# Chunk 7's keys projected ahead of chunk 6's scores, and half of the first subtraction moved from VectorE to GpSimd, in an attention-and-convolution kernel

## The chip, the core and the metric

The kernel runs on one core of one Trainium2 chip. The metric is the device time of one execution in microseconds (us); times below are those of the whole kernel unless a row says otherwise.

## What is computed

For each of four images x (256 channels, 64x64 pixels, so 4096 positions) the reference computes single-head attention over the positions and a 1x1 convolution of the attention's output joined with x:

```python
q = einsum('oc,bcn->bon', Wq, xf) + bq      # 32 channels
k = einsum('oc,bcn->bon', Wk, xf) + bk      # 32 channels
v = einsum('oc,bcn->bon', Wv, xf) + bv      # 256 channels
att = softmax(einsum('bdi,bdj->bij', q, k) / sqrt(32), axis=-1)   # 4096 x 4096 per image
out = gamma * einsum('bcj,bij->bci', v, att)
fused = einsum('oc,bchw->bohw', Wf, concatenate([out, x], axis=1)) + bf
```

## The kernel before

Every engine has its own hand-written program, and semaphores tie them together; there is no scheduler, so the order of the source lines is the order on the engine. An image is worked in two stages.

**Project.** The positions come in 8 chunks of 512. For each chunk TensorE makes keys and queries (`project_kq`, six matmuls into the bank `ps_p[:, 0]`), the values (`project_values`, into `ps_o`) and the two halves of the convolution of x (`convolve`). Each product is split into a high and a low part to keep precision, so an operand x has a `hi` tile, written by ScalarE (`split_x`), and a `lo` tile, written by VectorE (`split_x`, L623, which signals `x_split`). ScalarE takes keys and queries out of PSUM (`kq_hi`, L493 and L496), VectorE writes their low parts (`kq_lo`, L729 and L733, which signal `k_out` and `q_out`). In the same way the values go out by `values_out` (L508) and `values_lo` (L740, which signals `v_free`).

While an image is projected, the scores of its first block of 256 queries against the keys made so far are computed as well: a "quad" is 512 keys, so quad c belongs to chunk c. Such an `early_scores(q)` is four matmuls into two of the four `ps_s` banks on TensorE (L298), two copies to `raw` on ScalarE (L481, `raw_done`) and two running maxima on VectorE (L636, `fold_scores`, `max_done`), one per half of a quad. After quad 7 VectorE reduces the maxima across partitions in nine short instructions that each wait for the last (L641 to L671); the end of L671 signals `m_done`. It then subtracts the maxima from the two halves of quad 0 in place (`subtract_first`, L677), signals each half (`sub0_half`, `sub0_done`), and only then runs the two `values_lo` of chunk 7. ScalarE makes the exponentials of the two halves (L522, L525), and the same exponentials again in one piece into `ps_p` (L566), from which VectorE makes the low part (`split_p`, L682, `lo_done`). GpSimd subtracts for all later quads (`subtract_top`, L824).

**Attend.** 16 blocks of 256 queries, each with 8 quads. For a quad TensorE multiplies the exponentials with the values (`lead`: high part, `trail`: low part, L404) and makes the scores of 12 quads ahead (L396). For the first quad of an image the lead is `lead_first`: it starts with the first half of the quad after `hi0_half` and, tile by tile, `v_free`, and goes on to the second half after `hi_done`. Its trail waits for `lo_done`.

Image 0 is projected first; a loop of three passes then attends image b and projects image b + 1; image 3 is attended behind the loop. So the passage from project to attend happens four times: at the loop's entry, at its back edge (twice) and at its exit.

Of the kernel before, what the change touches and what calls it, by code (L numbers as in the profile page):

```python
# [6 lines left out]
ALU = mybir.AluOpType  # L7
# [3 lines left out]
P = 128  # L11
# [3 lines left out]
def attention_conv(nc, x, wkqT, wv, wf1T, wf2T, vectors, out):  # L15
# [7 lines left out]
    I = 256  # L23
    BLOCKS = N // I
# [3 lines left out]
    STEPS = BLOCKS * QUADS  # L28
# [29 lines left out]
    with ExitStack() as ctx:  # L58
# [3 lines left out]
        def sem(name):  # L62
            return ctx.enter_context(nc.semaphore(name))
# [5 lines left out]
        raw = sb("raw", [P, SLOTS, JQ, I], F32)  # L69
# [9 lines left out]
        top_m = sb("top_m", [P, OUTS, I], F32)  # L79
# [50 lines left out]
        top_j_done, top_t_done, top_group_done = sem("top_j_done"), sem("top_t_done"), sem("top_group_done")  # L130
        half_over, half_done, quarter_over = sem("half_over"), sem("half_done"), sem("quarter_over")
        quarter_done, half_filled, top_all_done = sem("quarter_done"), sem("half_filled"), sem("top_all_done")
        m_done, sub0_half, sub0_done, hi0_half = sem("m_done"), sem("sub0_half"), sem("sub0_done"), sem("hi0_half")
        sub_done, hi_done, p_done, lo_done, pv_done = (
            sem("sub_done"), sem("hi_done"), sem("p_done"), sem("lo_done"), sem("pv_done"))
        o_half_ready = sem("o_half_ready")
# [116 lines left out]
        def _(pe):  # L253
# [48 lines left out]
            def project(b, c, first):  # L302
                C = snap(pe, b * CHUNKS + c)
# [28 lines left out]
                def early_scores(q):  # L332
                    scores(b * HALVES, MADE[q], q % QUADS, q // QUADS)
# [38 lines left out]
                if c in BETWEEN:  # L372
                    early_scores(BETWEEN[c])
                if c == CHUNKS - 2:
                    early_scores(c)
                    project_kq(c + 1, C + 1)
                pe.wait_ge(conv_done, C * 2 + 1)
                convolve(ps_p[:, 1], 1)
                if c < CHUNKS - 2:
# [86 lines left out]
        def _(act):  # L466
# [17 lines left out]
            def project(b, c, first):  # L484
                C = snap(act, b * CHUNKS + c)
                start = first and c == 0
                finishing = not first and c == 0
                last_chunk = c == CHUNKS - 1

                def kq_hi(c, C):  # L490

                    act.wait_ge(kq_ready, C + 1)
                    nc.scalar.activation(keys[0:2 * CK, span(c)], ps_p[0:2 * CK, 0], ACT.Identity,  # L493
                                         bias=bkkqq[0:2 * CK]).then_inc(k_hi_done, 1)
                    for to in (0, 2 * CK):
                        last = nc.scalar.activation(queries[to:to + CK, span(c)], ps_p[2 * CK:R3, 0], ACT.Identity,  # L496
                                                    bias=bkkqq[2 * CK:R3])
                    last.then_inc(q_hi_done, 1)

                def conv_out(src, ot, C=C):  # L500
                    act.wait_ge(conv_ready, C * 2 + (ot + 1))
                    if not start:
                        act.wait_ge(conv_stored[ot], C * 16)
                    nc.scalar.activation(conv_st[:, ot], src, ACT.Identity, bias=bias[:, ot:ot + 1]).then_inc(conv_done, 1)  # L504

                def values_out(h):
                    act.wait_ge(v_ready, C * 2 + (h + 1))
                    nc.scalar.activation(val_hi[:, c * JC + 2 * h:c * JC + 2 * h + 2, 0:C_IN],  # L508
                                         ps_o[:, h].rearrange("p (j c) -> p j c", j=2), ACT.Copy).then_inc(v_hi_done, 1)

                def early_scores(q):
                    keep_scores(b * HALVES, MADE[q], q)

                if last_chunk:
                    early_scores(c)
                    conv_out(ps_p[:, 1], 1, C - 1)
                    values_out(0)
                    values_out(1)
                    conv_out(ps_p[:, 0], 0)
                    conv_out(ps_p[:, 1], 1)  # L520
                    act.wait_ge(sub0_half, b + 1)
                    nc.scalar.activation(hi[:, 0, 0:2 * I], raw[:, 0, 0:2].rearrange("p j i -> p (j i)"), ACT.Exp,  # L522
                                         scale=SCALE).then_inc(hi0_half, 1)
                    act.wait_ge(sub0_done, b + 1)
                    nc.scalar.activation(hi[:, 0, 2 * I:4 * I], raw[:, 0, 2:4].rearrange("p j i -> p (j i)"), ACT.Exp,  # L525
                                         scale=SCALE).then_inc(hi_done, 1)
                    act.wait_ge(conv_done, C * 2 + 2)
                    exponential(b * STEPS, 0, 0)
                    return
                if start:  # L530
                    split_x(0, 0)
                    act.wait_ge(wf2_loaded, 16)
                    nc.scalar.activation(wf2_hi[:], wf2_raw, ACT.Copy).then_inc(wf2_hi_done, 1)
                    act.wait_ge(vec_loaded, 16)
                    act.wait_ge(bkq_spread, 1)
                kq_hi(c, C)
                if start:
                    act.wait_ge(wvf_ready, 1)
                    nc.scalar.activation(wvf_hi[:], ps_o[:, :, 0:C_IN], ACT.Copy, scale=gam).then_inc(wvf_hi_done, 1)
                    act.wait_ge(wvf_split, 1)  # L540
                if finishing:
                    act.wait_ge(pv_done, b * STEPS)
                elif not start:
                    act.wait_ge(conv_ready, C * 2)
                split_x(b, c + 1)
                values_out(0)
                conv_out(ps_p[:, 1], 0)
                values_out(1)
                if c in BETWEEN:
                    early_scores(BETWEEN[c])  # L550
                if c == CHUNKS - 2:
                    early_scores(c)
                    kq_hi(c + 1, C + 1)
                else:
                    conv_out(ps_p[:, 1], 1)
                    early_scores(c)
# [40 lines left out]
        def _(dve):  # L597
# [73 lines left out]
                nc.vector.transpose(top_m[:, r], top_all[:].unsqueeze(2).broadcast_to((P, I // 32, 32))).then_inc(m_done, 1)  # L671

            def subtract_first(B):
                dve.wait_ge(m_done, B + 1)
                for half, done in enumerate((sub0_half, sub0_done)):
                    two = raw[:, 0, 2 * half:2 * half + 2]
                    nc.vector.tensor_tensor(two, two, top_m[:, 0].unsqueeze(1).broadcast_to((P, 2, I)),  # L677
                                            ALU.subtract).then_inc(done, 1)

            def split_p(Q, t):  # L680
                dve.wait_ge(p_done, Q + (t + 1))
# [39 lines left out]
            def project(b, c, first):  # L721
# [21 lines left out]
                def early_scores(q):  # L743
                    fold_scores(b * HALVES, MADE[q], None if q % QUADS == 0 else q // QUADS, q // QUADS)
# [24 lines left out]
                values_lo(1)  # L769
                if c in BETWEEN:  # L770
                    early_scores(BETWEEN[c])
                early_scores(c)
                if c == CHUNKS - 2:
                    kq_lo(c + 1, C + 1)

            def attend(b, n, r, last_image):
                B = snap(dve, b * BLOCKS + n)
# [39 lines left out]
        def _(pool):  # L817
# [18 lines left out]
            def project(b, c, first):  # L836
                if c == 0 and not first:
                    finish_image(b)
                if c == CHUNKS - 1:
                    pool.wait_ge(sub0_done, b + 1)  # L840

                    pool.sem_inc(sub_done, 1)
                    subtract_top(0, 1)

            def attend(b, n, r, last_image):
# [49 lines left out]
```

## Time and profile before

| | |
|---|---|
| time, median of 3 runs | 1976.95 us (1976.67 to 1977.15) |
| the profiled execution's own time | 1977.79 us |
| its span in the trace | 1976.0 us |
| TensorE matmul busy | 1958.5 us (99%) |
| VectorE busy | 1677.9 us (85%) |
| ScalarE busy | 1731.2 us (88%) |
| GpSimd busy | 1288.6 us (65%) |
| TensorE granted clock | 1.0 of full speed on the span's mean |

The time is the device time of an execution; the span runs from the first to the last instruction of the core. Engine names in rows: PE is TensorE's matmul, PEld its weight load, DVE is VectorE, ACT is ScalarE, POOL is GpSimd. L12 is line 12 of the kernel before.

### The profile page before, as it was taken

The page shows a single profiled execution, that of the slowest core. Times are in us where ns is not written, and L with a number is a line of the kernel's source. Part 1 is how long each engine was busy: PE and PEld are TensorE (multiplying, and loading weights), DVE is VectorE, ACT ScalarE, POOL GpSimd, SP SyncE. Part 2 cuts the span into 40 slices and gives each one's busy share as a digit, 9 for nine tenths or more (in the row PEclk, how much of TensorE's full clock was granted, in tenths as well). Part 3 has the DMA queues.
Part 4 walks back from the last instruction along what each step waited for, and adds up shares of the span by engine and source line. Part 5 has one row for each costly group of instructions (what it writes and reads, how often), then busy time and mean ns, then how long its engine had stood idle before and what let it go on. Part 6 is the DMA issues. An engine that isn't in the chain of part 4 may idle for free.

```text
span 1976.0 us, 46307 instructions
## 1 busy us (share of the span) xinstructions
PE 1958.5 (99%) x15720; PEld 1925.2 (97%) x15720; DVE 1677.9 (85%) x2676; ACT 1731.2 (88%) x2313; POOL 1288.6 (65%) x577
## 2 busy tenths in 40 slices
PE   9999999999999999999999999999999999999999
PEld 8899999999889999999988999999998999999998
DVE  6888988887788889988678888889867888888896
ACT  7899999997888999999788999999978899999996
POOL 0477777778047777777705777777760677777775
PEclk9999999999999999999999999999999999999999
DMA  4311111110321111111032111111104111111111
GB/s 138 89 20 18 18 21 21 21 18 16 117 79 23 18 18 18 21 21 22 12 124 72 23 22 17 17 19 21 22 12 134 39 23 22 21 16 17 20 22 17
DMA packets 297815, 69.69 MB, mean 35 GB/s; under 512 B 280528, under 2 KB 281296, under 8 KB 297680
## 3 DMA queue, kind: packets, MB, share of 16 engines
q1 hardware_dynamic: 296864, 67.90, 15.9%
q8 instruction: 67, 1.10, 0.2%
q14 instruction: 68, 0.56, 0.1%
q10 hardware_dynamic: 816, 0.13, 0.0%
HBM read 34.41 MB, written 33.55 MB: 34 GB/s over the span
## 4 chain that ended last, share of the span: by engine, by line
PE 93%; DVE 3%; ACT 2%; issue 2%; DMA 0%; POOL 0%; SPq 0%; ACTq 0%; DVEq 0%; POOLq 0%
PE ps_o L404 73%; PE ps_s L396 11%; PE ps_p L281 5%; PE ps_o L281 3%; PE ps_s L298 1%; DVE top L636 1%; ACT queries L496 1%; ACT hi L475 0%; DMA raw<-wf1T 0%; ACT raw L481 0%; ACT hi L559 0%; DVE val_lo L740 0%; DVE lo L682 0%; ACT ps_p L566 0%; ACT val_hi L508 0%
## 5 line engine op out<-in xcount | busy, mean ns | idle before, releaser
L824 POOL TENSOR_TENSOR raw<-raw,top_m 128x1024 f32<-128x1024 f32 x508 | 1209.1, 2415 | 498.3 <-DVE raw L677 258.3
L682 DVE TENSOR_TENSOR lo<-ps_p,hi 128x1024 fp32r<-128x1024 f32 x512 | 622.5, 1216 | 159.8 <-ACT ps_p L566 153.1
L636 DVE TENSOR_TENSOR top<-ps_s,top 128x512 f32<-128x512 f32 x960 | 658.4, 686 | 58.4 <-ACT raw L481 10.1
L559 ACT ACTIVATE hi<-raw 128x1024 fp32r<-128x1024 f32 x508 | 539.6, 1062 | 146.5 <-PE ps_o L404 137.3
L404 PE MATMUL ps_o<-val_hi,hi 128*128 128x258 f32 x4096 | 660.8, 283 | 5.8 <-DVE val_lo L740 5.6
L404 PE MATMUL ps_o<-val_lo,hi 128*128 128x256 f32 x4096 | 653.3, 281 | 0.0
L404 PE MATMUL ps_o<-val_hi,lo 128*128 128x258 f32 x4096 | 599.3, 284 | 0.2
L481 ACT ACTIVATE raw<-ps_s 128x512 f32<-128x512 f32 x1024 | 553.6, 594 | 28.6 <-PE ps_s L396 1.9
L404 PEld LDWEIGHTS ps_o<-val_hi,hi 128*128 128x128 f32 x4096 | 563.0, 189 | 7.8 <-DVE val_lo L740 5.4
L404 PEld LDWEIGHTS ps_o<-val_lo,hi 128*128 128x128 f32 x4096 | 560.5, 189 | 0.0
L404 PEld LDWEIGHTS ps_o<-val_hi,lo 128*128 128x128 f32 x4096 | 538.5, 190 | 1.3 <-DVE lo L682 0.6
L566 ACT ACTIVATE ps_p<-raw 128x1024 f32<-128x1024 f32 x512 | 518.3, 1012 | 8.2 <-DVE lo L682 5.6
L396 PE MATMUL ps_s<-queries,keys 96*128 (+1 forms) x1856 | 298.2, 283 | 0.0
L396 PEld LDWEIGHTS ps_s<-queries,keys 96*128 96x128 f32 x1856 | 255.5, 191 | 0.0
L830 POOL TENSOR_TENSOR result<-o_turn,result 128x512 f32<-128x512 f32 x63 | 81.6, 1296 | 174.7 <-DVE o_turn L700 174.7
L281 PE MATMUL ps_o<-wvf_hi,hi 128*128 128x256 f32 x256 | 71.8, 280 | 0.2 <-DVE bias L617 0.2
L281 PE MATMUL ps_o<-wvf_lo,hi 128*128 128x256 f32 x256 | 71.7, 280 | 0.0
L281 PE MATMUL ps_o<-wvf_hi,lo 128*128 128x256 f32 x256 | 71.7, 280 | 0.0
L694 DVE TENSOR_SCALAR o_norm<-ps_o,inv 128x256 f32<-128x256 f32 x128 | 61.9, 483 | 4.6
L504 ACT ACTIVATE conv_st<-ps_p,bias 128x512 f32<-128x512 f32 x64 | 43.9, 686 | 21.2 <-PE ps_p L281 21.1
L281 PE MATMUL ps_p<-hi,wf_hi 128*128 128x512 f32 x128 | 51.7, 404 | 2.3 <-ACT conv_st L504 2.3
L281 PEld LDWEIGHTS ps_o<-wvf_hi,hi 128*128 128x128 f32 x256 | 48.1, 188 | 3.0 <-DVE bias L617 0.6
(64 smaller groups left out, 1020.6 us busy)
## 6 DMA issues: line engine op xcount, KB each, us to landing
xf<-x SPq DMA_DIRECT2D x32, 512.0 KB, 3.8
conv_d<-conv_st SPq DMA_DIRECT2D x64, 256.0 KB, 2.1
result<-conv_d SPq DMA_DIRECT2D x512, 32.0 KB, 1.9
out<-result SPq DMA_DIRECT2D x510, 32.0 KB, 1.6
raw<-wf2T SPq DMA_DIRECT2D x1, 256.0 KB, 5.3
raw<-wv SPq DMA_DIRECT2D x1, 256.0 KB, 4.0
raw<-wf1T SPq DMA_DIRECT2D x1, 256.0 KB, 5.6
raw<-wkqT ACTq DMA_DIRECT2D x1, 64.0 KB, 2.3
```

The lines of the kernel that those rows point to most:

```text
L281: last = nc.tensor.matmul(dst, a(k), b(k), start=(i == 0), stop=(i == len(terms) - 1))
L396: last = nc.tensor.matmul(ps_s[:, (2 * a + half) % BANKS, jl], keys[:, j * P:(j + 1) * P], queries[:, bass.ds((n + a // QUADS) * I, I)], s ...
L404: last = nc.tensor.matmul(ps_o[:, i, 0:width], p[:, t % 2, jl * I + i * P:jl * I + (i + 1) * P], v[:, j, 0:width], start=opens and jl == 0 ...
L481: nc.scalar.activation(raw[:, slot, 2 * half:2 * half + 2], ps_s[:, (2 * made + half) % BANKS], ACT.Copy).then_inc(raw_done, 1)
L504: nc.scalar.activation(conv_st[:, ot], src, ACT.Identity, bias=bias[:, ot:ot + 1]).then_inc(conv_done, 1)
L559: nc.scalar.activation(hi[:, t % 2], raw[:, slot].rearrange("p j i -> p (j i)"), ACT.Exp, scale=SCALE).then_inc(hi_done, 1)
L566: nc.scalar.activation(ps_p[:].rearrange("p h n -> p (h n)"), raw[:, slot].rearrange("p j i -> p (j i)"), ACT.Exp, scale=SCALE).then_inc(p ...
L636: nc.vector.tensor_tensor(top[:, new], scores, top[:, new if half else old], ALU.max).then_inc(max_done, 1)
L682: nc.vector.tensor_tensor(lo[:, t % 2], ps_p[:].rearrange("p h n -> p (h n)"), hi[:, t % 2].bitcast(F32), ALU.subtract).then_inc(lo_done, 1)
L694: nc.vector.tensor_scalar(o_norm[:, i], ps_o[:, i, 0:C_IN], inv[:, i:i + 1], None, ALU.mult).then_inc(o_scaled, 1)
L824: nc.gpsimd.tensor_tensor(raw[:, slot], raw[:, slot], top_m[:, r].unsqueeze(1).broadcast_to((P, JQ, I)), ALU.subtract).then_inc(sub_done, 1)
L830: nc.gpsimd.tensor_tensor(result[:, r], o_turn[:].rearrange("p c i q -> p c (i q)"), result[:, r], ALU.add).then_inc(finished, 1)
```

## The change

Two edits, each on several engines.

1. In chunk 6, TensorE, ScalarE and VectorE now handle the keys and queries of chunk 7 ahead of the scores of quad 6; before they stood behind them.
2. In the last chunk VectorE subtracts from the first half of quad 0 alone. GpSimd waits for `m_done`, subtracts from the second half, and signals `sub_done` at its end, for which ScalarE's second exponential (L525) now waits. The semaphore `sub0_done` is gone; before, GpSimd waited for it and passed `sub_done` on without work of its own.

```diff
 # TensorE, project()
                 if c == CHUNKS - 2:
+                    project_kq(c + 1, C + 1)
                     early_scores(c)
-                    project_kq(c + 1, C + 1)
 # ScalarE, project()
-                    act.wait_ge(sub0_done, b + 1)
+                    act.wait_ge(sub_done, b * STEPS + 1)
...
                 if c == CHUNKS - 2:
+                    kq_hi(c + 1, C + 1)
                     early_scores(c)
-                    kq_hi(c + 1, C + 1)
 # VectorE, subtract_first() and project()
                 dve.wait_ge(m_done, B + 1)
-                for half, done in enumerate((sub0_half, sub0_done)):
-                    two = raw[:, 0, 2 * half:2 * half + 2]
-                    nc.vector.tensor_tensor(two, two, top_m[:, 0].unsqueeze(1).broadcast_to((P, 2, I)),
-                                            ALU.subtract).then_inc(done, 1)
+                two = raw[:, 0, 0:2]
+                nc.vector.tensor_tensor(two, two, top_m[:, 0].unsqueeze(1).broadcast_to((P, 2, I)),
+                                        ALU.subtract).then_inc(sub0_half, 1)
...
-                early_scores(c)
                 if c == CHUNKS - 2:
                     kq_lo(c + 1, C + 1)
+                early_scores(c)
 # GpSimd, project()
                 if c == CHUNKS - 1:
-                    pool.wait_ge(sub0_done, b + 1)
-
-                    pool.sem_inc(sub_done, 1)
+                    pool.wait_ge(m_done, b * BLOCKS + 1)
+                    two = raw[:, 0, 2:4]
+                    nc.gpsimd.tensor_tensor(two, two, top_m[:, 0].unsqueeze(1).broadcast_to((P, 2, I)),
+                                            ALU.subtract).then_inc(sub_done, 1)
                     subtract_top(0, 1)
```

What stands on VectorE from chunk 6's split of x to the first exponential's low part, of image 0 (L623 and L740 close chunk 6's values, L636 are the running maxima, L729 and L733 the low parts of chunk 7's keys and queries):

```order
 L623 TENSOR_TENSOR lo<-xf,hi 128x1024 [waits x_hi_done]
 L740 TENSOR_TENSOR val_lo<-ps_o,val_hi 128x512 [waits v_hi_done] x2
-L636 TENSOR_TENSOR top<-ps_s,top 128x512 [waits max_done,raw_done] x2
-L729 SCALAR_TENSOR_TENSOR keys<-ps_p,bkkqq,keys 32x512 [waits k_hi_done]
-L733 SCALAR_TENSOR_TENSOR queries<-ps_p,bkkqq,queries 32x512 [waits q_hi_done]
-L636 TENSOR_TENSOR top<-ps_s,top 128x512 [waits max_done,raw_done] x2
+L729 SCALAR_TENSOR_TENSOR keys<-ps_p,bkkqq,keys 32x512 [waits k_hi_done]
+L733 SCALAR_TENSOR_TENSOR queries<-ps_p,bkkqq,queries 32x512 [waits q_hi_done]
+L636 TENSOR_TENSOR top<-ps_s,top 128x512 [waits max_done,raw_done] x4
 L641 TENSOR_TENSOR top_j<-top 128x256 [waits max_done]
```

The maxima of quad 6 now stand behind the low parts of chunk 7's keys and queries, directly ahead of those of quad 7.

On TensorE, at the end of chunk 6 of image 0 (L281 with `wkq` is `project_kq` of chunk 7, L298 the scores of quad 6, L281 with `wf` the convolution):

```order
-L298 MATMUL ps_s<-queries,keys 128x256 [waits max_done,q_out,k_out]
-L298 MATMUL ps_s<-queries,keys 128x256
-L298 MATMUL ps_s<-queries,keys 128x256 [waits max_done]
-L298 MATMUL ps_s<-queries,keys 128x256
-L281 MATMUL ps_p<-hi,wkq_hi 128x512 [waits x_split]
+L281 MATMUL ps_p<-hi,wkq_hi 128x512 [waits x_split,q_out,k_out]
 L281 MATMUL ps_p<-lo,wkq_hi 128x512
 L281 MATMUL ps_p<-hi,wkq_lo 128x512
```

The wait for `x_split` now comes four score matmuls sooner; the scores follow behind the six matmuls of `project_kq`.

On GpSimd, at the end of chunk 7 of images 1 to 3 (L830 is the last addition of the image before):

```order
 L830 TENSOR_TENSOR result<-o_turn,result 128x512 [waits conv_loaded0]
 L840 REGISTER_ALU
-L824 TENSOR_TENSOR raw<-raw,top_m 128x1024 [waits sub0_done]
+L842 TENSOR_TENSOR raw<-raw,top_m 128x512 [waits m_done]
+L824 TENSOR_TENSOR raw<-raw,top_m 128x1024
 L170 REGISTER_ALU
```

A subtraction of half a quad stands ahead of quad 1's, and the wait is for the maxima themselves.

## Rows read from the trace of the kernel before

**Rows 1.** Page, busy times: engine, busy us, share of the span, instructions.
```profile
PE 1958.5 (99%) x15720; PEld 1925.2 (97%) x15720; DVE 1677.9 (85%) x2676; ACT 1731.2 (88%) x2313; POOL 1288.6 (65%) x577
```

**Rows 2.** Timeline, TensorE, image 1's passage: start, us, engine, line, operation [idle <-releaser].
```profile
554.48 0.46 PE L281 MATMUL ps_p<-hi,wkq_hi 128*128 128x512 f32 x1
...
557.13 0.39 PE L281 MATMUL ps_p<-hi,wf_lo 128*128 128x512 f32 x1
558.00 0.76 PE L298 MATMUL ps_s<-queries,keys 96*128 96x256 f32 x4 [0.48 <-DVE keys L729]
...
565.75 0.50 PE L404 MATMUL ps_o<-val_hi,hi 128*128 128x258 f32 x2 [1.37 <-DVE val_lo L740]
...
568.38 1.22 PE L404 MATMUL ps_o<-val_hi,lo 128*128 128x258 f32 x8
569.50 0.74 PE L404 MATMUL ps_o<-val_hi,hi 128*128 128x258 f32 x4
```

**Rows 3.** Timeline, VectorE, the same passage.
```profile
553.16 1.23 DVE L623 TENSOR_TENSOR lo<-xf,hi 128x1024 fp32r<-128x1024 f32 x1 [0.34 <-ACT hi L475]
...
555.62 1.48 DVE L636 TENSOR_TENSOR top<-ps_s,top 128x512 f32<-128x512 f32 x2
...
558.27 0.75 DVE L733 SCALAR_TENSOR_TENSOR queries<-ps_p,bkkqq,queries 32x512 fp32r<-32x512 f32 x1 [0.39 <-ACT queries L496]
559.17 1.49 DVE L636 TENSOR_TENSOR top<-ps_s,top 128x512 f32<-128x512 f32 x2 [0.15 <-ACT raw L481]
...
563.25 0.45 DVE L671 STREAM_TRANSPOSE top_m<-top_all 128x256 f32<-128x256 f32 x1
563.73 1.29 DVE L677 TENSOR_TENSOR raw<-raw,top_m 128x512 f32<-128x512 f32 x2
564.94 1.28 DVE L740 TENSOR_TENSOR val_lo<-ps_o,val_hi 128x512 fp32r<-128x512 f32 x2
567.10 1.23 DVE L682 TENSOR_TENSOR lo<-ps_p,hi 128x1024 fp32r<-128x1024 f32 x1 [0.87 <-ACT ps_p L566]
```

**Rows 4.** Timeline, ScalarE, the same passage.
```profile
556.15 0.68 ACT L493 ACTIVATE keys<-ps_p,bkkqq 64x512 fp32r<-64x512 f32 x1 [0.36 <-PE ps_p L281]
556.86 1.37 ACT L496 ACTIVATE queries<-ps_p,bkkqq 32x512 fp32r<-32x512 f32 x2
558.54 1.09 ACT L481 ACTIVATE raw<-ps_s 128x512 f32<-128x512 f32 x2 [0.31 <-PE ps_s L298]
...
565.00 0.62 ACT L522 ACTIVATE hi<-raw 128x512 fp32r<-128x512 f32 x1
...
566.04 1.02 ACT L566 ACTIVATE ps_p<-raw 128x1024 f32<-128x1024 f32 x1
568.39 1.06 ACT L559 ACTIVATE hi<-raw 128x1024 fp32r<-128x1024 f32 x1 [1.33 <-POOL raw L824]
```

**Rows 5.** Timeline, VectorE's L671 and GpSimd's L824 behind it, second block of image 1.
```profile
585.19 0.45 DVE L671 STREAM_TRANSPOSE top_m<-top_all 128x256 f32<-128x256 f32 x1
...
585.72 2.42 POOL L824 TENSOR_TENSOR raw<-raw,top_m 128x1024 f32<-128x1024 f32 x1 [3.93 <-DVE top_m L671]
```

**Rows 6.** Timeline, GpSimd then VectorE, third block of image 1.
```profile
602.67 1.29 POOL L830 TENSOR_TENSOR result<-o_turn,result 128x512 f32<-128x512 f32 x1 [2.71 <-DVE o_turn L700]
603.92 4.78 POOL L824 TENSOR_TENSOR raw<-raw,top_m 128x1024 f32<-128x1024 f32 x2
...
608.23 0.75 DVE L641 TENSOR_TENSOR top_j<-top 128x256 f32<-128x256 f32 x1
```

**Rows 7.** Instructions of L641: count, shortest/median/longest ns, first and last start.
```profile
L641 DVE TENSOR_TENSOR top_j<-top x64: 424/425/1160, 70.4 to 1938.1; 128x256 f32<-128x256 f32 x64
```

**Rows 8.** Timeline, ScalarE's L559 in image 0, then image 2.
```profile
77.39 1.06 ACT L559 ACTIVATE hi<-raw 128x1024 fp32r<-128x1024 f32 x1 [0.61 <-POOL raw L824]
...
1058.86 1.06 ACT L559 ACTIVATE hi<-raw 128x1024 fp32r<-128x1024 f32 x1 [1.63 <-issue]
```

**Rows 9.** Waits of the whole kernel: who waited for whom, total us, times, longest.
```profile
PE ps_o L404 <- DVE val_lo L740: 5.6, 4, 1.4
```

More of the change, by code:

```diff
@@ L132, in attention_conv @@
         quarter_done, half_filled, top_all_done = sem("quarter_done"), sem("half_filled"), sem("top_all_done")
-        m_done, sub0_half, sub0_done, hi0_half = sem("m_done"), sem("sub0_half"), sem("sub0_done"), sem("hi0_half")
+        m_done, sub0_half, hi0_half = sem("m_done"), sem("sub0_half"), sem("hi0_half")
         sub_done, hi_done, p_done, lo_done, pv_done = (
```

## The prediction

> **What bounds the kernel now.** I read the busy times first: TensorE is busy for 1958.5 us, 99% of the span, the next engine for 88% [rows 1]. So what counts is where TensorE stands still, and for whom. The view of waits answers that: its largest named wait is at L404 and comes four times, 5.6 us in all [rows 9], once for each image: the start of `lead_first`. Then I read the passage of image 1 engine by engine; its copies in the other images have the same durations within some 0.1 us, but for one row that I come to.
>
> TensorE stops twice in it [rows 2]. The last convolution matmul of chunk 6 starts at 557.13 and such matmuls follow each other at some 0.24, so quad 7's scores could start at 557.37; they start at 558.00, held for the low part of chunk 7's keys. Then `lead_first` starts at 565.75 after 1.37 of idle.
>
> What ends that second stop is a chain on VectorE [rows 3]: maxima of quad 7 from 559.17 to 560.66, the nine instructions that end with L671 at 563.70 (call this T: `m_done`), the two subtractions, then the two `values_lo` from 564.94, the first of which ends at about 565.6. ScalarE's L522 (565.00 to 565.62) ends at the same moment [rows 4]. A second chain, L522, L525, L566, L682, ends at 568.33 and TensorE's trail starts at 568.38 [rows 2 to 4]: lead and scores are just covered. Behind the trail TensorE is the bound for the whole image. So whatever delays the trail is paid in full, four times, and what makes TensorE early ahead of 565.75 is lost in the stop.
>
> **Edit 1, the keys first.** On TensorE `project_kq(7)` needs `x_split`, which is L623's end, 553.16 + 1.23 = 554.39 [rows 3]; in the trace it starts at 554.48 [rows 2]. Before, quad 6's scores filled the time up to there. Put in front, it still can't start before 554.48: a new stop of about 0.5 in place of cover, and not one row of the keys comes earlier. ScalarE's L493 stays at 556.15 and the queries end at 558.23 [rows 4]. VectorE's key part no longer stands behind L636 (555.62 to 557.10) and can go at 556.87 rather than 557.13, so `k_out` comes 0.26 sooner. TensorE then does the scores of quad 6 and the convolution, and reaches quad 7's scores at about 557.85, unheld: 0.3 ahead of before when it gets to the values. That is the edit's gain, and it ends in the stop before `lead_first`.
>
> The price is on VectorE. L733 waits for the queries of ScalarE and still ends at 559.02 [rows 3]. The maxima of quad 6, before done in a stretch in which VectorE had nothing else (555.62 to 557.10), now stand behind it, directly ahead of quad 7's. A pair of L636 takes 1.49 and its two halves of 0.69 are 0.11 apart, so two pairs take 1.49 + 0.11 + 1.49 = 3.09: from 559.05 to 562.14 instead of 560.66. ScalarE is no longer the limit: its four L481 run from 558.25 in two pairs of 1.09 [rows 4] and the last ends at 560.4, while VectorE comes to it at 561.4. So T slips by **1.48**, to 565.18.
>
> **Edit 2, GpSimd's half.** VectorE's part is one subtraction, T + 0.03 to T + 0.72 (0.69 of the pair's 1.29 [rows 3]). Then L522 runs from T + 0.75 to T + 1.37, and `lead_first` starts 0.13 behind its end as before: T + 1.50 = 566.68. The first `values_lo` is now at T + 0.63 to T + 1.3, no longer last; the edit takes 0.6 off that path. `lead_first` is thus 0.93 late, not 1.48, and with its scores (at most 2.63, the distance from 565.75 to 568.38 [rows 2]) it would be over at 569.3.
>
> The other half decides the trail. GpSimd starts 0.08 behind L671's end [rows 5], at T + 0.08. The trace of before has no such subtraction of 128x512; L830 with that many elements takes 1.29, with 1.25 from its start to the next one's [rows 6], and half of L824's 2.42 is 1.21. I take 1.3. Alone it would end at T + 1.38, hardly behind L522's room on ScalarE (T + 1.27).
>
> But it reads SBUF twice while VectorE's subtraction of the first half, also with both inputs in SBUF, runs from T + 0.03. L641 is such a VectorE instruction: it takes 425 ns in the median and up to 1160 [rows 7]. The row at 608.23 shows why: it took 0.75, to 608.98, and GpSimd's pair of L824 had run from 603.92 to 608.70 [rows 6]; VectorE did its 0.42 only once GpSimd was nearly through. So the two exclude each other, and here VectorE is the first by about 0.05. I charge GpSimd with VectorE's 0.69 less what its own start hides, 0.55 to 0.65: the half ends at about T + 1.95 = 567.1, against T + 1.32 for VectorE's own.
>
> The Trainium skill ("SBUF — State Buffer", section "Who interferes with whom") states this as a rule: a VectorE instruction with two SBUF inputs and a GpSimd instruction that reads SBUF hold a shared port pair exclusively, and whoever comes second blocks. It speaks against moving this half to run beside the other; without it the sum below would be 2.2 us smaller.
>
> From there durations of [rows 3, 4]: L525 at 567.13, L566 0.52 later at 567.65, end 568.67, L682 568.71 to 569.94, trail at 569.99. Before it was 568.38: **1.6 late**. Lead and scores (569.3) are covered by that. GpSimd's next, quad 1's subtraction, ends at 567.1 + 2.4 = 569.5, so L559 can be over at 570.6, before the trail's end plus one step, 569.99 + 1.1 = 571.1. No cost there in images 0 and 3.
>
> In images 1 and 2 L559 starts 1.33 and 1.63 after L566's end, where GpSimd had been ready before (565.21 + 2.4 = 567.6; the releaser named in the row is wrong) [rows 4, 8]; in image 0 it is 0.61. The difference is the loop's back edge on ScalarE. It ends at 568.39, which is 3.2 after ScalarE had passed its last wait. If it counts from L566 it moves by 1.6, if from the passed wait (565.1, now 567.1) by 2.0, and the first matmul of quad 1, which in image 1 starts 0.05 behind L559's end [rows 2], goes with it. I take 1.8 for these two. The Trainium skill ("Runtime: NRT & Kernel Launch", "Instruction fetch mechanics") has it that a taken branch to a page not at hand stalls for a fetch; the trace agrees in so far as only the two taken edges show it.
>
> **Sum.** 1.6 + 1.8 + 1.8 + 1.6 = **6.8 us** more. Against the profiled execution's own 1977.79 that is 1984.6; this execution lies 0.84 above the median of the runs, so for the median 1976.95 I give **1983.7**. What a measurement of this kernel can tell from no change is about 0.2%, 3.95 us.
>
> **Rivals.**
> - *GpSimd isn't blocked* (the maxima are broadcast from a small tile, and VectorE's reads may be over before GpSimd's begin). The half ends at T + 1.38, L525 at 566.6, trail at 569.45: 1.07 late in images 0 and 3, 1.1 to 1.5 in the others. Sum 4.3 to 5.1 us, 1981.3 to 1982.0.
> - *GpSimd gets to read first*: the lead of VectorE is only 0.05 [rows 3, 5]. Then the half that everything waits for is blocked for over 1 us: sub0_half at T + 1.9, L522 to T + 2.6, L566 from T + 3.0, trail at T + 5.35 = 570.5, 2.15 late: 8.6 us, 1985.6. Against it: VectorE's instruction starts within the 0.03 usual behind its own signal.
> - *The maxima don't slip, and the gains count*: not slower. It needs T late by less than about 0.5, the room that `values_lo` leaves VectorE. Then `k_out`'s stop is gone, TensorE and ScalarE are 0.3 early up to the last convolution, L522 starts at 564.7, and each passage gains 0.3: 1.2 us, 1975.8, within what can't be told. It would take the queries' low part (L733) 1 us sooner, which nothing in the rows offers: ScalarE is bound to 554.48.
> - *TensorE's wait of 0.5 at 554.0 adds to the rest.* It can't: 557.85 is still ahead of 558.00.
>
> **How the numbers follow.** Forecast (exclusive reads, VectorE first, 6.0 to 7.6 us) 0.55; unblocked 0.2; GpSimd first 0.1; maxima not late 0.08, of which a gain over 0.2% would need more than 1 us per passage from stops that are 2.3 in all (0.63, 0.13 in slower scores, 1.5): 0.03; a mixture below 4 us, T late by 1 only because folds of four run closer together, 0.07. Range: unblocked at its lower side to GpSimd first, 1980.8 to 1986.2. Slower by over 0.2%: 0.85; within: 0.12; faster: 0.03.
>
> **What the profile after would show.** TensorE's first `project_kq(7)` matmul still 1.3 after L623's start, with an idle of 0.5 ahead of it; no stop ahead of quad 7's scores; four L636 in a row behind L733 and L671 about 1.5 later relative to L623 (before: 10.1 apart, after: 11.6); the half on GpSimd either 1.3 long or, if blocked, 1.8 to 2.0; the idle ahead of `lead_first` grown from 1.4 to 2.6, and from its start to the trail 3.3 instead of 2.6. The forecast fails if L733 comes sooner, if L636 in a row are faster than 0.8 each, or if the second half is ready before T + 1.4.

## The result, and the profile after

The changed kernel takes 1984.41 us, median of 6 runs (1984.29 to 1985.68), against 1976.88 for the kernel before on the same chip (1976.35 to 1977.29): ratio 1.0039, 95% interval 1.0029 to 1.0049. It is 7.5 us slower; 1983.7 was forecast. The profiled execution's own time is 1984.38, its span 1982.6.

The page's busy times for the changed kernel, to set beside [rows 1]:

```profile
PE 1960.9 (99%) x15720; PEld 1929.3 (97%) x15720; DVE 1675.8 (85%) x2672; ACT 1731.4 (87%) x2313; POOL 1295.2 (65%) x581
```

TensorE's work is the same; the difference is in its stops. The view of waits shows them, with the four at L404 now waiting for L522 and twice as long as in [rows 9]:

```profile
PE ps_o L404 <- ACT hi L522: 10.6, 4, 2.9
```

The timeline of VectorE in image 1's passage, to set beside [rows 3] (the whole trace lies 1.27 later here, mostly since image 0's passage was longer):

```profile
554.43 1.23 DVE L623 TENSOR_TENSOR lo<-xf,hi 128x1024 fp32r<-128x1024 f32 x1 [0.34 <-ACT hi L475]
...
558.13 0.74 DVE L729 SCALAR_TENSOR_TENSOR keys<-ps_p,bkkqq,keys 32x512 fp32r<-32x512 f32 x1 [1.15 <-ACT keys L493]
559.53 0.75 DVE L733 SCALAR_TENSOR_TENSOR queries<-ps_p,bkkqq,queries 32x512 fp32r<-32x512 f32 x1 [0.66 <-ACT queries L496]
560.31 3.08 DVE L636 TENSOR_TENSOR top<-ps_s,top 128x512 f32<-128x512 f32 x4
...
565.99 0.45 DVE L671 STREAM_TRANSPOSE top_m<-top_all 128x256 f32<-128x256 f32 x1
566.47 0.69 DVE L677 TENSOR_TENSOR raw<-raw,top_m 128x512 f32<-128x512 f32 x1
...
569.90 1.22 DVE L682 TENSOR_TENSOR lo<-ps_p,hi 128x1024 fp32r<-128x1024 f32 x1 [1.55 <-ACT ps_p L566]
```

L671 starts 11.56 behind L623 instead of 10.09 (the chain from L641 to L671 is ten instructions in either kernel, not nine, and equally long); the four maxima stand in one row of 3.08, and in front of them VectorE now idles for 1.15 where it took quad 6's maxima before.

ScalarE and GpSimd in the same passage, to set beside [rows 4, 5]:

```profile
566.90 0.69 ACT L504 ACTIVATE conv_st<-ps_p,bias 128x512 f32<-128x512 f32 x1 [2.14 <-DMA conv_d<-conv_st]
567.49 0.62 ACT L522 ACTIVATE hi<-raw 128x512 fp32r<-128x512 f32 x1
568.32 0.63 ACT L525 ACTIVATE hi<-raw 128x512 fp32r<-128x512 f32 x1 [0.21 <-POOL raw L842]
568.86 1.01 ACT L566 ACTIVATE ps_p<-raw 128x1024 f32<-128x1024 f32 x1
571.23 1.06 ACT L559 ACTIVATE hi<-raw 128x1024 fp32r<-128x1024 f32 x1 [1.36 <-POOL raw L824]
...
566.51 1.78 POOL L842 TENSOR_TENSOR raw<-raw,top_m 128x512 f32<-128x512 f32 x1 [61.61 <-DVE top_m L671]
```

GpSimd's half takes 1.78 in all four passages and ScalarE waits for it. L504 here shows something not foreseen: the last convolution's copy waited 2.14 for the store of chunk 6's second half, whose own copy ScalarE now makes later. In image 1 that pushed L522 by 0.3; it isn't what held the trail.

TensorE in the same passage, to set beside [rows 2]:

```profile
555.72 0.50 PE L281 MATMUL ps_p<-hi,wkq_hi 128*128 128x512 f32 x1 [0.30 <-DVE lo L623]
...
559.10 0.64 PE L298 MATMUL ps_s<-queries,keys 96*128 96x256 f32 x4
...
568.24 0.50 PE L404 MATMUL ps_o<-val_hi,hi 128*128 128x258 f32 x2 [2.89 <-ACT hi L522]
...
571.18 1.23 PE L404 MATMUL ps_o<-val_hi,lo 128*128 128x258 f32 x8 [0.31 <-DVE lo L682]
572.35 0.75 PE L404 MATMUL ps_o<-val_hi,hi 128*128 128x258 f32 x4
```

From L623's start to the first matmul of quad 1 this passage takes 17.92 (572.35 - 554.43), before 16.34 (569.50 - 553.16 in [rows 2, 3]). The same difference of starts in all four passages:

| image | before | after | more |
|---|---|---|---|
| 0 | 16.18 | 17.87 | 1.69 |
| 1 | 16.34 | 17.92 | 1.58 |
| 2 | 16.65 | 18.57 | 1.92 |
| 3 | 16.26 | 18.51 | 2.25 |

The sum, 7.44, is nearly the whole change of the medians (7.53). (The two profiled spans differ by 6.6. Of the rest 0.6 lies ahead of the first passage, where image 0's L623 starts at 62.40 instead of 62.98; over all the profiled runs that start lies between 61.97 and 62.98, so no gain of the change can be read from it.)

Images 2 and 3 hold a term that no step of the prediction had. The windows view of the changed kernel in image 2 (columns: stretch, its length, busy time and count of PE, PEld, DVE, ACT, POOL, granted clock, DMA share, GB/s):

```profile
1061.00:1062.00 1.00, 1.00 (x9) 1.00 (x8) 0.18 (x1) 0.79 (x1) 1.00 (x1) 0.71 0.09 29
1062.00:1063.00 1.00, 1.00 (x6) 1.00 (x6) 1.00 (x1) 0.00 (x0) 1.00 (x2) 0.50 0.03 8
1063.00:1064.00 1.00, 1.00 (x7) 1.00 (x6) 0.05 (x1) 0.87 (x1) 1.00 (x1) 0.50 0.07 27
1064.00:1065.00 1.00, 1.00 (x7) 1.00 (x7) 0.00 (x0) 1.00 (x2) 1.00 (x2) 0.58 0.87 231
```

The granted clock drops to 0.50, 1.2 of 2.4 GHz, while TensorE is at work again after its stop, and so four score matmuls that take 0.64 elsewhere take 1.06 there:

```profile
1059.93 0.50 PE L404 MATMUL ps_o<-val_hi,hi 128*128 128x258 f32 x2 [2.60 <-ACT hi L522]
...
1062.43 1.06 PE L396 MATMUL ps_s<-queries,keys 96*128 96x256 f32 x4
1063.28 1.82 PE L404 MATMUL ps_o<-val_hi,lo 128*128 128x258 f32 x8
```

Relative to L671's end (T), quad 1's first matmul comes at 5.81 and 5.91 in images 0 and 1, whose clock stayed at 1.00, and at 6.57 and 6.51 in images 2 and 3. So the slow clock costs some 0.7 each, 1.4 of the 7.44. In the profile of the kernel before, the clock is 1.00 in all four passages.

### The profile page after: what moved, and what is told of

It is laid out like the page before. It is cut to its first block, busy times and chain, and to the rows that moved or that the text cites. A ratio compares the mean times of both kernels' runs of the same rounds, so it can differ in the third digit from the quotient of the medians.

```text
span 1982.6 us, 46306 instructions
## 1 busy us (share of the span) xinstructions
PE 1960.9 (99%) x15720; PEld 1929.3 (97%) x15720; DVE 1675.8 (85%) x2672; ACT 1731.4 (87%) x2313; POOL 1295.2 (65%) x581
## 4 chain that ended last, share of the span: by engine, by line
PE 88%; issue 8%; ACT 2%; DVE 1%; POOL 0%; DMA 0%; ACTq 0%; DVEq 0%; POOLq 0%; SPq 0%
PE ps_o L404 73%; PE ps_s L396 11%; PE ps_p L281 3%; PE ps_o L281 1%; PE ps_s L298 1%; ACT queries L496 0%; ACT raw L481 0%; DVE lo L682 0%; DVE top L636 0%; ACT hi L475 0%; ACT ps_p L566 0%; DMA conv_d<-conv_st 0%; POOL raw L842 0%; DVE lo L623 0%; ACT conv_st L504 0%
## 5 line engine op out<-in xcount | busy, mean ns | idle before, releaser
L824 POOL TENSOR_TENSOR raw<-raw,top_m 128x1024 f32<-128x1024 f32 x508 | 1208.8, 2413 | 239.8 <-DVE top_m L671 239.8
L636 DVE TENSOR_TENSOR top<-ps_s,top 128x512 f32<-128x512 f32 x960 | 658.5, 686 | 59.0 <-ACT raw L481 8.9
L404 PE MATMUL ps_o<-val_hi,hi 128*128 128x258 f32 x4096 | 661.5, 283 | 10.6 <-ACT hi L522 10.6
L559 ACT ACTIVATE hi<-raw 128x1024 fp32r<-128x1024 f32 x508 | 539.7, 1062 | 147.5 <-PE ps_o L404 137.8
L404 PE MATMUL ps_o<-val_lo,hi 128*128 128x256 f32 x4096 | 654.3, 281 | 0.0
L404 PE MATMUL ps_o<-val_hi,lo 128*128 128x258 f32 x4096 | 599.9, 284 | 1.2 <-DVE lo L682 1.1
L404 PEld LDWEIGHTS ps_o<-val_hi,hi 128*128 128x128 f32 x4096 | 563.8, 189 | 12.5 <-DVE val_lo L740 9.3
L404 PEld LDWEIGHTS ps_o<-val_lo,hi 128*128 128x128 f32 x4096 | 561.3, 189 | 0.0
L404 PEld LDWEIGHTS ps_o<-val_hi,lo 128*128 128x128 f32 x4096 | 539.6, 191 | 2.0 <-DVE lo L682 2.0
L566 ACT ACTIVATE ps_p<-raw 128x1024 f32<-128x1024 f32 x512 | 518.2, 1012 | 7.7 <-DVE lo L682 4.9
L830 POOL TENSOR_TENSOR result<-o_turn,result 128x512 f32<-128x512 f32 x63 | 81.5, 1294 | 175.2 <-DVE o_turn L700 175.2
L842 POOL TENSOR_TENSOR raw<-raw,top_m 128x512 f32<-128x512 f32 x4 | 7.1, 1778 | 257.9 <-DVE top_m L671 257.9
L281 PE MATMUL ps_o<-wvf_hi,hi 128*128 128x256 f32 x256 | 71.9, 281 | 0.2 <-DVE bias L617 0.2
L281 PE MATMUL ps_o<-wvf_lo,hi 128*128 128x256 f32 x256 | 71.8, 280 | 0.0
L281 PE MATMUL ps_o<-wvf_hi,lo 128*128 128x256 f32 x256 | 71.7, 280 | 0.0
L504 ACT ACTIVATE conv_st<-ps_p,bias 128x512 f32<-128x512 f32 x64 | 43.9, 685 | 23.6 <-PE ps_p L281 19.5
L281 PE MATMUL ps_p<-hi,wf_hi 128*128 128x512 f32 x128 | 51.6, 403 | 2.3 <-ACT conv_st L504 2.3
```

What stands on the lines that cost most here:

```text
L281: last = nc.tensor.matmul(dst, a(k), b(k), start=(i == 0), stop=(i == len(terms) - 1))
L404: last = nc.tensor.matmul(ps_o[:, i, 0:width], p[:, t % 2, jl * I + i * P:jl * I + (i + 1) * P], v[:, j, 0:width], start=opens and jl == 0 ...
L559: nc.scalar.activation(hi[:, t % 2], raw[:, slot].rearrange("p j i -> p (j i)"), ACT.Exp, scale=SCALE).then_inc(hi_done, 1)
L566: nc.scalar.activation(ps_p[:].rearrange("p h n -> p (h n)"), raw[:, slot].rearrange("p j i -> p (j i)"), ACT.Exp, scale=SCALE).then_inc(p ...
L636: nc.vector.tensor_tensor(top[:, new], scores, top[:, new if half else old], ALU.max).then_inc(max_done, 1)
L824: nc.gpsimd.tensor_tensor(raw[:, slot], raw[:, slot], top_m[:, r].unsqueeze(1).broadcast_to((P, JQ, I)), ALU.subtract).then_inc(sub_done, 1)
```

## The experiments

Each was timed in rounds beside the kernel before on the same chip (its medians there: 1977.03 for the first four, 1976.66 for the scores between, 1976.91 for the last two). "T" is L671's end, "lead" and "trail" the starts of `lead_first` and of its low part, "sum" the four passages from L623 to quad 1's first matmul, less the 65.43 of the kernel before. "Slow" counts the passages with a stretch at half clock. T, lead and trail are the range over the four.

| kernel | T - L623 | lead - T | trail - T | slow | sum | median us | ratio (95%) |
|---|---|---|---|---|---|---|---|
| before | 10.5 | 2.0 to 2.1 | 4.6 to 4.7 | 0 | | 1976.88 | |
| changed | 12.0 to 12.1 | 1.5 to 1.8 | 4.7 to 5.3 | 2 | 7.4 | 1984.41 | 1.0039 (1.0029 to 1.0049) |
| keys first alone | 12.0 to 12.1 | 2.0 to 2.1 | 6.0 to 6.4 | 4 | 12.8 | 1985.52 | 1.0044 (1.0030 to 1.0058) |
| GpSimd's half alone | 10.5 to 10.6 | 2.0 to 2.1 | 4.7 to 4.8 | 0 | 1.2 | 1978.58 | 1.0008 (0.9999 to 1.0017) |
| half in turn | 12.0 to 12.1 | 1.5 to 1.7 | 5.0 to 5.7 | 3 | 8.6 | 1985.07 | 1.0042 (1.0028 to 1.0056) |
| filled ahead of edge | 12.0 to 12.1 | 1.5 to 2.7 | 4.7 to 6.1 | 1 | 7.8 | 1985.94 | 1.0044 (1.0031 to 1.0058) |
| scores between | 11.4 | 1.5 to 2.2 | 4.7 to 5.8 | 3 | 6.6 | 1982.41 | 1.0029 (1.0018 to 1.0040) |
| maxima again | 12.0 to 12.1 | 2.0 to 2.1 | 4.6 to 5.4 | 1 | 6.5 | 1984.30 | 1.0043 (1.0029 to 1.0057) |
| filled behind edge | 12.0 to 12.1 | 1.5 | 4.7 to 5.5 | 2 | 7.6 | 1984.31 | 1.0037 (1.0023 to 1.0050) |

### Edit 1 alone

```diff
# the kernel before, with, on TensorE, ScalarE and VectorE in chunk 6:
-                    early_scores(c)
-                    project_kq(c + 1, C + 1)
+                    project_kq(c + 1, C + 1)
+                    early_scores(c)
```

> Edit 1 without edit 2: chunk 7's keys ahead of quad 6's scores, both halves of the first subtraction on VectorE as before. Theory (the four running maxima in a row behind L733 make m_done 1.5 us late, and the passage pays it): L671 about 1.5 us later relative to L623 (11.6 instead of 10.1), lead_first starts 2.05 us behind the end of L671 as in the kernel before, so 1.4 to 1.5 us per passage, 5.6 to 6.0 in all, and up to 0.7 more for each passage in which TensorE's clock falls: 1982.5 to 1985.5. Rival (GpSimd's slow half is what costs): the time stays within 2 us of the kernel before, under 1979.

T slips by 1.5 as with both edits, and the median is 8.5 above the kernel before. Lead and trail can be read without the clock only in part, since it fell in all four passages of the profiled run. In image 0, where the windows view has

```profile
76.00:80.00 4.00, 3.11 (x14) 3.11 (x15) 2.66 (x4) 2.98 (x5) 3.58 (x2) 0.50 0.93 279
80.00:84.00 4.00, 4.00 (x25) 4.00 (x24) 2.51 (x3) 2.66 (x4) 4.00 (x3) 0.65 0.53 86
```

the slow stretch is longer than any of the changed kernel. The five runs lie between 1984.19 and 1989.28, against 1982.5 to 1985.5 expected: two of them are above 1988, the median just at the upper end. The profiled one is the slowest. The clock's share differs from run to run. "Up to 0.7" for a fall was too little: quad 1's first matmul comes at T + 6.96 to T + 8.15 here, and at T + 5.55 to T + 5.57 in the kernel with VectorE held (below), which has the same T, L522 and lead and kept its clock in three passages. A fall costs 1.4 to 2.6 here. The first edit alone makes a loss of the changed kernel's size; the rival that GpSimd's half is the cost is out.

### Edit 2 alone

```diff
# the changed kernel, with the three orders of chunk 6 as before:
-                    project_kq(c + 1, C + 1)
-                    early_scores(c)
+                    early_scores(c)
+                    project_kq(c + 1, C + 1)
```

> Edit 2 without edit 1: the order of chunk 6 as before, the second half of quad 0 subtracted by GpSimd. Theory: m_done isn't late; GpSimd's half takes 1.8 us because it waits for VectorE's read, ends 1.86 behind L671's end, where ScalarE could have taken it at 1.82; the trail comes 0.1 later, four times: 1977.0 to 1977.8, no difference to be told. Rival (GpSimd's half is the cost): 0.5 us or more per passage, over 1979. Second rival (the relief of values_lo makes lead_first earlier and that counts): under 1976.3.

T isn't late, lead is where it was, the trail is 0.1 later as expected. But the median is 1978.58, outside the 1977.0 to 1977.8 that was expected and 1.6 above the kernel before. The interval (0.9999 to 1.0017) just holds 1, though all eleven runs (1977.92 to 1979.09) lie above all fifteen of the kernel before (1976.34 to 1977.62). The rest lies behind the trail, in images 1 and 2, at ScalarE's L559:

```profile
566.09 1.01 ACT L566 ACTIVATE ps_p<-raw 128x1024 f32<-128x1024 f32 x1
569.06 1.06 ACT L559 ACTIVATE hi<-raw 128x1024 fp32r<-128x1024 f32 x1 [1.96 <-issue]
```

The loop's back edge leaves ScalarE idle for 1.96 here, 1.33 before. That costs 0.7 in image 1 and 0.3 in image 2.

> The same kernel as edit 2 alone, a second look at ScalarE's back edge: in the first look L559 came 1.95 and 1.84 us behind L566's end in the two loop passages, against 1.33 and 1.63 in the kernel before. If the place of the edge is fixed by the program, the same two numbers come again within 0.05; if it depends on what the transfers do at that moment, they differ.

The second profile gives 1.85 and 1.62 (first: 1.96 and 1.86), in a run of 1978.46.

> The kernel before, a second look at the same two numbers (1.33 and 1.63 in the first). Fixed by the program: the same again within 0.05. Chance: others.

The kernel before gives 1.38 and 1.61 (first: 1.33 and 1.63), in a run of 1977.55. So the kernel before keeps its two numbers, and this one's differ by 0.1 and 0.2 between its two profiles, both far above in image 1 and one of them in image 2. Neither "fixed" nor "chance" fits; what sets the edge's length stays open.

### GpSimd's half in its turn

```diff
-                    pool.wait_ge(m_done, b * BLOCKS + 1)
+                    pool.wait_ge(sub0_half, b + 1)
```

> The changed kernel, but GpSimd's half waits for sub0_half, the end of VectorE's half, instead of m_done, so that the two never read at once. Theory (the two exclude each other, and 0.5 of the 1.78 us is waiting): the instruction now takes 1.27 to 1.32 us, ends about 2.1 behind L671 instead of 1.85, and the time is 0.2 to 0.3 us per passage longer, 1985.0 to 1985.8. Rival (a half quad simply takes 1.78 us on GpSimd): it still takes 1.78, ends 2.55 behind L671, the trail is 0.7 later each time, 1987 or more.

GpSimd's timeline in image 3, kernel with the half in turn:

```profile
1551.70 1.28 POOL L842 TENSOR_TENSOR raw<-raw,top_m 128x512 f32<-128x512 f32 x1 [62.35 <-DVE raw L677]
```

The same instruction takes 1.28 when VectorE doesn't read beside it and 1.78 when it does. Half a microsecond was the wait for VectorE's reads, and the rival of a slow shape is out. L525 comes at T + 2.12 instead of T + 1.88, and where the clock stayed up (image 3) the trail is at T + 4.98 instead of T + 4.75. The median 1985.07 is as expected, but by itself it shows little: the profiled run had three slow passages against two, and the intervals of the two kernels overlap. The 1.28 and the trail are the evidence.

### The stop filled with matmuls, ahead of the edge

```diff
                     convolve(ps_p[:, 1], 1)
+                    pe.wait_ge(max_done, b * HALVES + 2 * MADE[c] + 2)
+                    for _ in range(16):
+                        nc.tensor.matmul(ps_s[:, 0, 0], keys[:, 0:P], queries[:, 0:I], start=True, stop=True)
```

The matmuls are additional work whose result is not read.

> The changed kernel with 16 score-sized matmuls behind the last convolution, into a ps_s bank that is free then and whose content nobody reads; they take 1.9 of the 2.6 us for which TensorE stands still ahead of lead_first. Theory (the stop makes the clock fall to half in two passages of the profiled run, 0.7 us each): no stretch at half clock, and 1.2 to 1.6 us less, 1982.8 to 1983.2. Rival (the fall has nothing to do with the stop, or costs nothing): 1984.4 or more.

This failed: 1985.94, slower than the changed kernel. The timeline of TensorE in image 1:

```profile
564.89 2.08 PE L346 MATMUL ps_s<-queries,keys 96*128 96x256 f32 x16
568.52 0.50 PE L407 MATMUL ps_o<-val_hi,hi 128*128 128x258 f32 x2 [1.55 <-DVE val_lo L743]
```

The filler ends at 567.0, the exponential it waits for was there at T + 1.37 = 567.5, and `lead_first` still starts only at 568.52, T + 2.38 (image 2: T + 2.68). In images 0 and 3, where no back edge is taken, it starts at T + 1.5. So TensorE has a back edge too, 1.55 and 1.81 here, which the stop had covered; the filler pushed it out. The clock still fell in one passage, image 1, behind the 2.08 of filler and a stop of only 1.55, and stayed up in image 2 behind 1.81. Where it stayed up and no edge is taken, the filler changed nothing: images 0 and 3 take 17.89 and 17.81, image 0 of the changed kernel 17.87.

### The stop filled behind the edge

```diff
                 def lead_first():
+                    pe.wait_ge(max_done, b * HALVES + 2 * MADE[CHUNKS - 1] + 2)
+                    for _ in range(8):
+                        nc.tensor.matmul(ps_s[:, 0, 0], keys[:, 0:P], queries[:, 0:I], start=True, stop=True)
                     pe.wait_ge(hi0_half, b + 1)
```

> The changed kernel with 8 score-sized matmuls (1.0 us, their result is not read) at the start of lead_first, so behind the loop's back edge on TensorE, instead of 16 ahead of it. Theory (the filler ahead of the edge made TensorE come late to lead_first, since the edge takes it 1.5 us or more that the stop had covered): lead_first starts 1.5 to 1.8 us behind T in all passages again, and no passage is later than in the changed kernel; if a shorter stop keeps the clock up, 1983.0 to 1983.6. Rival (filler matmuls of any place don't keep the clock up): 1984.4 as the changed kernel.

TensorE in image 1:

```profile
565.17 0.40 PE L281 MATMUL ps_p<-hi,wf_lo 128*128 128x512 f32 x1
566.50 1.21 PE L426 MATMUL ps_s<-queries,keys 96*128 96x256 f32 x8 [0.94 <-issue]
568.16 0.50 PE L404 MATMUL ps_o<-val_hi,hi 128*128 128x258 f32 x2 [0.46 <-ACT hi L525]
```

Lead is at T + 1.5 in every passage, which supports the reading of the edge. It is also seen directly: in images 0 and 3 the filler follows the last convolution matmul at once, in images 1 and 2 only after 0.94 and 1.18 for which the profile names nothing to wait for. So its length isn't fixed: 0.94 and 1.18 here, 1.55 and 1.81 with the filler ahead of it. But the clock fell in images 0 and 1 all the same, and the time is that of the changed kernel, 1984.31. In image 0 the stop was 1.63, in image 1 it was 0.94 and 0.46 with 1.21 of matmuls between. That filler keeps the clock up is not shown; here it did not.

### Quad 6's scores between keys and queries

```diff
 # ScalarE, kq_hi, behind the keys; VectorE, kq_lo, behind the low part of the keys (chunk 7 alone)
+                    if between:
+                        between()            # early_scores(CHUNKS - 2)
```

> The changed kernel with another order on ScalarE and VectorE alone: ScalarE copies quad 6's scores between chunk 7's keys and its queries, VectorE runs quad 6's maxima between the low part of the keys and that of the queries. TensorE's order is the changed one. Theory (m_done is late because the maxima stand in one row behind the queries): they move into a stretch in which VectorE waited, 557.6 to 559.1 in the frame of the kernel before, the queries come 1.05 us later, and L671 is 11.05 behind L623 instead of 11.56: 0.5 us per passage less than the changed kernel, 1982.0 to 1982.8 with the same clock. Rival (the stop of TensorE ahead of project_kq is what costs): no difference to the changed kernel, 1984.2 to 1984.6.

VectorE's timeline of image 1 in that kernel (its L624, L637 and L736 are L623, L636 and L733 of the others):

```profile
553.39 1.23 DVE L624 TENSOR_TENSOR lo<-xf,hi 128x1024 fp32r<-128x1024 f32 x1 [0.34 <-ACT hi L475]
...
557.88 1.49 DVE L637 TENSOR_TENSOR top<-ps_s,top 128x512 f32<-128x512 f32 x2
559.47 0.75 DVE L736 SCALAR_TENSOR_TENSOR queries<-ps_p,bkkqq,queries 32x512 fp32r<-32x512 f32 x1
560.25 1.49 DVE L637 TENSOR_TENSOR top<-ps_s,top 128x512 f32<-128x512 f32 x2
...
564.33 0.45 DVE L672 STREAM_TRANSPOSE top_m<-top_all 128x256 f32<-128x256 f32 x1
```

The last row is 10.94 behind the first (11.05 expected, 11.56 in the changed kernel), and the median is 2.0 under the changed kernel's, inside what was expected. The intervals of the two overlap, but the slowest of the seven runs (1983.87) is under the fastest of the changed kernel (1984.29), and image 0, which kept its clock in both, takes 17.25 instead of 17.87. TensorE's order is the changed one in both, and its stop ahead of `project_kq` is still there; that it isn't the cost is shown by the next kernel, which has no such stop. In images 1 and 2 the last convolution's copy again waited for the store (1.89 and 1.72), so that L522 comes only at T + 1.44 and T + 1.26 and lead at T + 2.2 and T + 2.0.

### The kernel before with VectorE held for 1.5 us

```diff
 # VectorE, last chunk, behind the maxima of quad 7
+                    for again in range(2):
+                        dve.wait_ge(max_done, b * HALVES + 2 * MADE[c] + 2)
+                        dve.wait_ge(again_done, b * 2 + again)
+                        nc.vector.tensor_tensor(top[:, 0], top[:, 0], top[:, 0], ALU.max).then_inc(again_done, 1)
+                    dve.wait_ge(again_done, b * 2 + 2)
```

> The kernel before, with nothing moved, but VectorE takes the maximum of a 128x512 tile with itself twice, in a row, behind quad 7's running maxima: a delay of 1.5 to 1.6 us on the way to m_done and nothing else (the result is not changed by it). Theory (the late m_done alone makes the change's loss): T is 12.1 behind L623's start, trail and lead as in the run with the keys first alone, 1.4 to 1.6 us per passage and 0.7 to 1.4 for each passage in which the clock falls: 1983 to 1986.5. Rival (the loss comes from TensorE's new stop or from another order of the queries): under 1980.

VectorE's timeline, image 1:

```profile
560.11 1.49 DVE L636 TENSOR_TENSOR top<-ps_s,top 128x512 f32<-128x512 f32 x2 [0.16 <-ACT raw L481]
561.72 1.42 DVE L751 TENSOR_TENSOR top<-top 128x512 f32<-128x512 f32 x2
563.17 0.42 DVE L641 TENSOR_TENSOR top_j<-top 128x256 f32<-128x256 f32 x1
```

Nothing was moved, and the loss is there: 1984.30, within the interval of the changed kernel (five runs, 1983.41 to 1989.44). In images 0 to 2, with the clock up (in the windows view image 2 is the stretch from 1057), a passage is 1.36, 1.31 and 0.98 longer; in image 3, with 0.81 for 1549 to 1558, it is 2.89 longer.

```profile
1057.00:1066.00 9.00, 6.15 (x51) 6.03 (x50) 6.38 (x12) 6.79 (x10) 6.57 (x3) 1.00 0.52 171
1549.00:1558.00 9.00, 6.26 (x39) 6.29 (x40) 6.55 (x10) 6.70 (x10) 6.83 (x3) 0.81 0.41 98
```

So a T that is 1.51 to 1.55 later costs 1.0 to 1.4 per passage with the clock up, a little less than the slip. The changed kernel pays more. Its quad 1 starts at T + 5.81 and T + 5.91 in the passages with the clock up, here at T + 5.55 to T + 5.57, although its lead is 0.2 to 0.5 sooner. Here L525 comes at T + 1.36 and TensorE goes from lead to trail without a stop; there L525 waits for GpSimd's half until T + 1.88, and the trail for the low part. Some 0.3 per passage is thus edit 2's, once T is late.

## Why the prediction was right, and where its sum was not

**The keys don't come sooner.** `project_kq(7)` starts 1.29 behind L623's start, as forecast 1.3, with an idle of 0.28 to 0.37 ahead of it where 0.5 was forecast. Its stop ahead of quad 7's scores is gone, as forecast.

**T slips by 1.48.** Measured 1.47 (11.56 against 10.09). This carries the result: T is 1.45 to 1.58 later in each passage, 6.0 in all, against a loss of 7.44. The kernel that only holds VectorE shows that a late T is enough by itself for the most of it: 1.36, 1.31 and 0.98 for the passages with the clock up, and more where it fell. "Paid in full" is a little too strong.

**GpSimd's half is blocked.** Forecast 1.8 to 2.0 long and done at T + 1.95; it took 1.78 and was done at T + 1.85. The size taken off for its own start was too small: the wait is 0.50, not 0.55 to 0.65. That VectorE gets in first was right four times out of four. L525 came at T + 1.88 and the trail, clock apart, at T + 4.75 (forecast 4.81). For the trail's "1.6 late" 1.69 and 1.53 were measured in images 0 and 1, from L623's start.

**Lead.** T + 1.50 forecast, 1.47 to 1.57 measured, and 1.80 in image 1, by the wait of L504 for the store.

**The back edge, the term that was too large.** I took 1.8 for images 1 and 2, halfway between an edge that counts from L566 (1.6) and one that counts from ScalarE's last wait (2.0). L559 stood 1.36 and 1.34 behind L566's end in the two. Image 1 (1.33 before) fits the first, and was 1.58 longer. Image 2 (1.63 before) fits neither: there the edge gave 0.3 back. The term should have been 1.6 and 1.3, and a rule that the edge counts from L566 is not shown.

**The clock, the term that was missing.** Without it the four passages would make some 6.1 (7.44 less 1.36), or 1983.0; with it they come to 1984.3, the measured time. I had read the clock at 1.00 through the stops of the kernel before and taken it for granted behind a stop twice as long. So 6.8 against 7.5 is nearer than the terms deserve: an edge charged 0.8 too much (1.8 + 1.8 against 1.58 and 1.92 - 0.66) and a clock charged 1.4 too little partly cancelled; that closeness is luck, the slip of T and GpSimd's half are not.

**The rivals.** "Not blocked" is out by the 1.78 against 1.28. "GpSimd first" did not happen, though its 1985.6 is 1.2 us from the measured time and the forecast's 1983.7 is 0.7 from it: the time alone would hardly have told the two apart, the rows do. "The maxima don't slip" is out by T. The range's ends, 1980.8 and 1986.2, lie 0.5 and 0.6 outside the rivals' own sums (1981.3 and 1985.6), a margin for which no working is given.

**Left open.** Why the back edge on ScalarE is longer with GpSimd's half alone (1.62 to 1.96) than in the changed kernel (1.35). It isn't ScalarE's program alone: that is the changed kernel's in the one filled ahead of the edge, which has 1.82 in image 1 and 1.36 in image 2. And why the clock falls in one passage and not in its twin. Over the profiled runs without filler it fell in 0 of 16 passages with a stop of 1.3 to 1.4 (the kernel before and GpSimd's half alone, two profiles each) and in 13 of 20 with a stop of 1.9 to 3.2 (changed, keys first alone, half in turn, scores between, maxima again). These counts say that a longer stop makes a fall likelier. They don't make its length the cause by itself: 1.86 fell and 2.89 didn't, and in the two filled kernels the clock fell in 3 of 8 passages, behind stops of 1.63 and 1.55 and behind 0.94 and 0.46 with matmuls between.

No version here beats the kernel before. The nearest is GpSimd's half alone, 1.6 above it by the medians; its interval doesn't tell that from no change, though all of its runs lie above all of the kernel before's.

## What to carry to other kernels

Before moving work forward on one engine, look at what gap it filled on the others: quad 6's maxima cost nothing where VectorE waited for keys, and made T 1.5 us later, four times, where they stood between the queries and the reduction that everything waits for. A step can only be pulled ahead if its own input is earlier; here it was bound to `x_split` and won nothing. And when a stop of the busiest engine grows, charge a fall of its clock as a term of its own, with a chance, instead of reading the clock off the shorter stop.

## What was not expected of the hardware

- TensorE's granted clock fell to half in 13 of 20 passages after stops of 1.9 to 3.2 us, and in none of 16 after stops of 1.3 to 1.4. With filler matmuls in the stop it still fell in 3 of 8. A fall cost some 0.7 us in the changed kernel's images 2 and 3, and 1.4 to 2.6 with the keys first alone. The runs of that kernel spread over 5 us, those of the kernel with VectorE held over 6.
- A GpSimd subtraction blocked by VectorE's reads shows the wait inside its own duration (1.78 against 1.28), not as idle time ahead of it.
- The loop's back edge costs TensorE 0.94 to 1.81 us (four passages of the two filled kernels; `lead_first` at T + 2.4 and 2.7 instead of T + 1.5 where the filler stood ahead of it). ScalarE stands still for 1.21 to 1.96 behind L566 in the passages with an edge, over all the profiles, and for 0.55 to 1.08, part of it a wait for GpSimd, in those without. In the kernel before the first was hidden wholly, the second for the most part.
